# Graph attention layer: node rows fetched once per edge tile into a ring, column lists counted on chip, two macro buffers

## Chip, cores and metric

One core of one Trainium2 chip. The metric is device time of one execution in microseconds. The kernel before: 1252.72 us, the median of 3 runs (1251.4 to 1257.12). A change of less than 0.5% is about what a measurement of this kernel can't tell from none.

## What is computed

A graph attention layer on 6250 nodes and 100000 edges sorted by destination, 128 features, 8 heads of 16, then a residual and a normalization:

```python
hf = nfeat @ W_fc;  h = hf.reshape(N, 8, 16)
el = einsum(h, attn_l);  er = einsum(h, attn_r)
e  = leaky_relu(el[src] + er[dst], 0.2)
ex = exp(e - segment_max(e, dst)[dst])
agg = segment_sum(ex / segment_sum(ex, dst)[dst] * h[src], dst)
out = agg + bias + hf / (indeg + 1) + segment_sum(efeat @ W_e + b_e, dst) / max(indeg, 1)
result = layernorm(x + out)
```

`src` is random, so the rows `h[src]` have to be gathered from memory by index; `efeat` is read in order.

## The kernel before

Sizes: 128 edges make an edge tile (ET = 782 tiles), 128 nodes a node tile (NT = 49). An edge tile that crosses from one node tile to the next has to be used for both, so the work is a list of **columns**, each one pair of an edge tile and a node tile: COLS = 782 + 49 = 831, padded to 832. 16 columns (MC) make a **macro**; there are NM = 52. `ttab` holds the edge tile of each column, `ktab` its node tile, `btab` which of two PSUM banks it sums into; an engine loads 16 or 17 numbers of such a table into its registers with `columns(...)` and uses them as addresses.

The program has three parts.

*First stages* (lines 339 to 364, 422 to 440, 494 to 556, 698 to 769, 872 to 992). x (12 chunks of 4 node tiles and a tail) goes through a ring of XR = 4 buffers: load (ACT queue, L698), transpose (PE, L505), copy (ACT, L703), projection with W_fc and both attention vectors (PE, L515), copy to `stage` (ACT, L714) and er to its table (L715), store to `node_table` in DRAM (SP, L356). Row n of `node_table` is h of node n and its 8 el values, 136 words. Beside it the column lists are counted: the first destination of each tile is loaded as one row (L342), spread by PE, compared with 896 column numbers on DVE and summed (L898, L906), written to DRAM (L347) and read back as rows (L350), then masks are made and spread by PE and ACT (L554, L768). POOL gathers src and dst once per column (L434, 14 indirect DMAs).

*Macros* (52, in a hardware loop whose body holds three of them, since RING = 3). For each macro m:
- SP loads 16 blocks of edge features into `rows[:, r, c, 0:128]`, one DMA per column (`load_ef`, L372), once PE's sums of macro m - 3 have freed the place.
- POOL gathers, one indirect DMA per column, 128 rows of `node_table` into `rows[:, r, c, HF:ROW]` (`gather`, L452), by the indices that ACT copied to `src_now` (L756).
- DVE builds one-hot matrices `Sb` (edge by node, L1010), ACT widens them to float32 `S` (L801), PE turns them (L611) and ACT places them as `ST` (L778).
- A chain of small steps makes the running maximum of el per node and from it the exponents. It goes: ACT copies el of all 16 columns out of `rows` (`take_el`, L789); PE transposes (L597, L599); ACT (L791) and DVE (L1035) scan; PE spreads to nodes (L561) and, in `to_edges`, back to edges (L561); DVE makes the exponents (L1117 to L1133); ACT takes exp (`weights`, L796); DVE multiplies the gathered h with the weights in place (L1152, four instructions of 4 columns).
- PE sums the 16 columns into a PSUM pair, one float32 product of 265 columns each (`sums`, L577, L583), and DVE adds the pair to the accumulators (`add_in`, L1018).

The order on each engine is written by hand in `slot(u, ...)`: while macro u is weighted, macro u - 1 is summed and macro u + 1 is prepared.
- PE, slot u (L631): sums(u-1), turn_el(u+1), to_edges(u), turn_runs, turn_S, maxima_to_nodes(u+1).
- ACT, slot u (L803): stage_er(u) (16 copies with addresses from registers, L785), fac(u) (L807), take_el(u+1), place_ST(u+1, 0), weights(u), place_ST(u+1, 1), widen(u+1).
- DVE, slot u (L1057): maxima of u to fd (L1070 to L1108), add_in(u-1), run_maxima(u+1), exponents(u), rescale, products(u), masks(u+1), build(u+2), starts(u+2).

*End* (L385 to L418, 465 to 487, 658 to 692, 831 to 867, 1190 to 1272): 7 batches of 7 node tiles are normalized, transposed, multiplied with W_e and written.

```python
def take_el(m, r, round_g):                              # ACT, L787
    act.wait_ge(rows_gathered[r], round_g)
    nc.scalar.activation(el_now[:, :, :], rows[:, r, :, EX:ROW], ACT.Copy).then_inc(el_taken, 1)
```

Of the kernel before, what the change touches and what calls it, by code (L numbers as in the profile page):

```python
# [27 lines left out]
P = 128  # L28
# [27 lines left out]
def gat_layer(nc, x, src, dst, ef, w_fc, attn_l, attn_r, bias, w_e, b_e, out):  # L56
# [11 lines left out]
    ACT_BLOCKS = 3  # L68
    KD = NT
    RING = 3  # L70
# [7 lines left out]
    assert NM == 1 + RING * ((NM - 1) // RING) and MC * H == P  # L78
    XC = 4
    NXC = (NT - 1) // XC  # L80
    XR = 4
    assert NXC % XR == 0 and NXC * XC == NT - 1
# [4 lines left out]
    with ExitStack() as ctx:  # L87
# [8 lines left out]
        tk_dram = nc.dram_tensor("tk_dram", (2, CP), I32, kind="Internal").ap()  # L96
# [6 lines left out]
        ST = sb("ST", [P, MC, P], BF16)  # L103

# [5 lines left out]
        ones_row = sb("ones_row", [1, P])  # L110

        dlocT = sb("dlocT", [P, CP])
        lastT = sb("lastT", [P, CP])
        startT = sb("startT", [P, CP])
# [7 lines left out]
        zeros_b = sb("zeros_b", [P, P], BF16)  # L122

        src_now = sb("src_now", [P, RING, MC], I32)
        start_rep = sb("start_rep", [P, MC, H])
        el_now = sb("el_now", [P, MC, H])
# [29 lines left out]
        def scratch(first, places, words):  # L156
            return (acc[:, first:first + places * XC * words].rearrange("p (h c d) -> p h c d", h=places, c=XC),
                    first + places * XC * words)

        xin, used = scratch(0, XR + 1, D)  # L160
        xT, used = scratch(used, 2, P)
        at_stage = used
        stage, used = scratch(used, XR + 1, TW)
# [3 lines left out]
        W7 = NB * P  # L167

        def piece(n):
            return flat[:, MC * RS + n * W7:MC * RS + (n + 1) * W7]  # L170

        def piece_S(n, k=1):
            return flat_S[:, n * W7:(n + k) * W7]

        dcol_i = piece(0).bitcast(I32).rearrange("p (b e) -> p b e", e=P)
        scol_i = piece(1).bitcast(I32).rearrange("p (b e) -> p b e", e=P)
        dcol = piece(2).rearrange("p (b e) -> p b e", e=P)
        scol = piece(3).rearrange("p (b e) -> p b e", e=P)
        dloc = piece(4).rearrange("p (b e) -> p b e", e=P)
        lastc = piece(5).rearrange("p (b e) -> p b e", e=P)  # L180
        startc = piece(6).rearrange("p (b e) -> p b e", e=P)
        krow = piece(7)[0:1, :]
        stb = piece_S(0)
        cmp_t = [piece_S(1)] + [piece(n) for n in range(2, NB + 1)]
        first_i = piece_S(2)[0:1, :].bitcast(I32)
        tile_i = piece_S(3)[0:1, :].bitcast(I32)
        first_s = piece_S(4)[0:1, :]
        kmrow = piece_S(0, 3)[0:1, :].rearrange("p (a c) -> p a c", a=3)
        kmrow_b = piece_S(5)[0:1, :]
        sid_i = sb("sid_i", [P, NB], I32)  # L190
        sid = sb("sid", [P, NB])
        tcnt = sb("tcnt", [P, NB])
# [3 lines left out]
        k_i = sb("k_i", [P, NB], I32)  # L196
# [12 lines left out]
        ps_proj = [ps_main, [ps_e, ps_t]]  # L209
        el_t, start_t = ps_x[:, 0:P], ps_x[:, P:2 * P]  # L210
# [9 lines left out]
        ones_ready = sem("ones_ready")  # L220
        weights_loaded = sem("weights_loaded")
# [4 lines left out]
        x_loaded = [sem(f"x_loaded{n}") for n in range(XR + 1)]  # L226
# [3 lines left out]
        projection_copied = sem("projection_copied")  # L230
        rows_staged = sem("rows_staged")
        table_stored = [sem(f"table_stored{n}") for n in range(XR + 1)]
        pre_steps = sem("pre_steps")

        firsts_summed = sem("firsts_summed")
        firsts_spread = sem("firsts_spread")
        blocks_compared = sem("blocks_compared")
        counts_summed = sem("counts_summed")
        columns_counted = sem("columns_counted")
        src_gathered = sem("src_gathered")  # L240
        dst_gathered = sem("dst_gathered")
        tk_stored = sem("tk_stored")
        tk_loaded = sem("tk_loaded")
# [3 lines left out]
        mask_rows_ready = sem("mask_rows_ready")  # L247
        masks_spread = sem("masks_spread")
        masks_placed = sem("masks_placed")
        first_stages_done = sem("first_stages_done")  # L250

        indices_placed = sem("indices_placed")
        pool_waited = sem("pool_waited")
        rows_gathered = [sem(f"rows_gathered{n}") for n in range(RING)]
# [55 lines left out]
        x_f, hf_f = pairs(1)  # L310
        t_f, o_f = pairs(2)

        def table_S(n, words):
            return flat_S[:, n * BANK:n * BANK + words]

        den_f = table_S(0, NT * H).rearrange("p (k h) -> p k h", h=H)
        rden_f = table_S(1, NT * H)
        deg_f = table_S(2, NT * 2).rearrange("p (k c) -> p k c", c=2)

        node_f = table_S(3, NT * 3)  # L320
        sc_f = table_S(4, 2 * EB * 3).rearrange("p (n k c) -> p n k c", n=2, c=3)
        stat_f = table_S(5, 2 * 7 * EB).rearrange("p (n s k) -> p n s k", n=2, s=7)
        junk_f = flat_S[:, 6 * BANK:6 * BANK + EB * D].rearrange("p (k d) -> p k d", d=D)
        y_f = flat_S[:, 6 * BANK + EB * D:6 * BANK + 3 * EB * D].rearrange("p (n k d) -> p n k d", n=2, d=D)
# [8 lines left out]
        LOOPS = (NM - 2) // RING  # L333
        G16 = MC * 16

        @block.sync
        def _(sp):

# [9 lines left out]
            sp.dma_start(tk_dram[1, :].rearrange("(b p) -> p b", p=P), k_i[:, :]).then_inc(tk_stored, 16)  # L348
            sp.wait_ge(tk_stored, 32)
            sp.dma_start(ttab[:, :], tk_dram[0:1, :]).then_inc(tk_loaded, 16)  # L350
            sp.dma_start(ktab[:, :], tk_dram[1:2, :]).then_inc(tk_loaded, 16)

            with sp.Fori(0, NXC // XR) as i:
                for h in range(XR):
# [942 lines left out]
```

## Time and profile before

| | us |
|---|---|
| median of 3 runs | 1252.72 |
| the profiled execution, its own time | 1250.2 |
| its span, first to last instruction | 1248.3 |
| busy: PE 828.0, DVE 723.3, ACT 426.8, POOL 867.8 | |

How to read the views: all times are us from the start of the span, one execution. In a timeline each line has start, duration, engine, line of the kernel, operation, output <- input, how many instructions were merged, and in brackets how long the engine sat idle before and what ended that. "PEld" is the weight load of PE; "SPq" and "ACTq" are the queues that issue DMAs. "issue" names idle time that ended with nothing the profile shows, such as an engine's own register and branch instructions. The duration of an indirect DMA on POOL is POOL's work to write its descriptors, not the transfer.

### The profile page before, as it was taken

The page shows a single profiled execution, that of the slowest core. Times are in us where ns is not written, and L with a number is a line of the kernel's source. Part 1 is how long each engine was busy: PE and PEld are TensorE (multiplying, and loading weights), DVE is VectorE, ACT ScalarE, POOL GpSimd, SP SyncE. Part 2 cuts the span into 40 slices and gives each one's busy share as a digit, 9 for nine tenths or more (in the row PEclk, how much of TensorE's full clock was granted, in tenths as well). Part 3 has the DMA queues.
Part 4 walks back from the last instruction along what each step waited for, and adds up shares of the span by engine and source line. Part 5 has one row for each costly group of instructions (what it writes and reads, how often), then busy time and mean ns, then how long its engine had stood idle before and what let it go on. Part 6 is the DMA issues. An engine that isn't in the chain of part 4 may idle for free. (4 is left out here: it accounts for less than half of the span.)

```text
span 1248.3 us, 29746 instructions
## 1 busy us (share of the span) xinstructions
PE 828.0 (66%) x8230; PEld 690.0 (55%) x8231; DVE 723.3 (58%) x2204; ACT 426.8 (34%) x1509; POOL 867.8 (70%) x874
## 2 busy tenths in 40 slices
PE   4625676776676777767676666676776676765773
PEld 3514565665565655555565555555665555554663
DVE  3553646464646565655556565646474747464695
ACT  3522424232323333232324242424242424232176
POOL 1377777777777777777777777777777777771362
PEclk9856676777777868877878788787888787876987
DMA  3953343434343434434444434343444343433053
GB/s 61 208 144 90 89 118 94 121 97 116 92 118 92 120 94 115 117 95 100 112 105 106 108 103 124 88 115 94 117 102 113 88 124 88 123 87 71 17 147 88
DMA packets 182442, 131.08 MB, mean 105 GB/s; under 512 B 30284, under 2 KB 168798, under 8 KB 182336
## 3 DMA queue, kind: packets, MB, share of 16 engines
q0 software_dynamic: 27072, 58.91, 20.6%
q1 hardware_dynamic: 148928, 68.05, 19.9%
q10 hardware_dynamic: 6336, 3.15, 1.1%
q14 instruction: 92, 0.75, 0.2%
q8 instruction: 14, 0.23, 0.1%
HBM read 123.38 MB, written 6.61 MB: 104 GB/s over the span
## 5 line engine op out<-in xcount | busy, mean ns | idle before, releaser
L452 POOL DMA_INDIRECT rows<-node_table,src_now x832 | 814.6, 979 | 269.8 <-issue 237.7
L583 PE MATMUL ps_pair<-rows,S 128*128 128x265 f32 x1664 | 488.1, 463 | 0.0
L583 PEld LDWEIGHTS ps_pair<-rows,S 128*128 128x128 f32 x1664 | 388.3, 237 | 87.6
L1018 DVE TENSOR_TENSOR acc<-acc,ps_pair 128x265 f32 x104 | 44.8, 431 | 261.5 <-PE ps_pair L583 253.5
L1152 DVE TENSOR_TENSOR rows<-rows 128x512 f32<-128x512 f32 x208 | 131.6, 695 | 15.1 <-ACT rows L796 13.1
L577 PE MATMUL ps_pair<-Sb,zeros_b 128*128 128x265 bf16 x52 | 20.0, 384 | 179.9 <-issue 155.2
L778 ACT ACTIVATE ST<-ps_st 128x1024 bf16<-128x1024 bf16 x104 | 105.6, 1017 | 97.1 <-PE ps_st L611 79.2
L789 ACT ACTIVATE el_now<-rows 128x128 f32<-128x128 f32 x52 | 16.9, 326 | 353.5 <-DMA rows<-node_table,src_now 353.5
L1010 DVE TENSOR_TENSOR Sb<-iota_row,dlocT 128x512 bf16<-128x512 f32 x208 | 130.5, 685 | 0.0
L599 PE MATMUL ps_x<-ident,el_now 128*128 128x128 f32 x52 | 18.9, 364 | 151.1 <-ACT el_now L789 151.1
L577 PEld LDWEIGHTS ps_pair<-Sb,zeros_b 128*128 128x128 bf16 x52 | 5.4, 103 | 184.8 <-issue 160.3
L599 PEld LDWEIGHTS ps_x<-ident,el_now 128*128 128x128 f32 x52 | 7.7, 149 | 169.2 <-ACT el_now L789 169.2
L785 ACT ACTIVATE nodes<-er_parts 128x24 f32 x832 | 99.4, 231 | 0.0
L801 ACT ACTIVATE S<-Sb 128x2048 f32<-128x2048 bf16 x52 | 99.0, 1904 | 0.0
L807 ACT ACTIVATE fac<-fd 128x8 f32<-128x8 f32 x52 | 10.8, 209 | 252.1 <-DVE fd L1108 252.1
L1035 DVE TENSOR_TENSOR_SCAN runmax<-startS,ps_x 128x128 f32<-128x128 f32 x52 | 21.9, 421 | 127.7 <-ACT startS L791 71.3
L561 PE MATMUL ps_f<-V,Sb 128*128 128x9 bf16 x2496 | 73.3, 169 | 18.1 <-DVE V L1054 18.1
L561 PE MATMUL ps_t<-nodes,ST 128*128 128x16 bf16 x2496 | 80.3, 190 | 5.3 <-DVE nodes L1098 5.3
L561 PEld LDWEIGHTS ps_f<-V,Sb 128*128 128x128 bf16 x2496 | 69.9, 99 | 24.4 <-DVE V L1054 24.0
L561 PEld LDWEIGHTS ps_t<-nodes,ST 128*128 128x128 bf16 x2496 | 75.6, 100 | 11.7 <-issue 5.9
L611 PE MATMUL ps_st<-ident_b,Sb 128*128 128x128 bf16 x832 | 72.1, 256 | 0.0
L611 PEld LDWEIGHTS ps_st<-ident_b,Sb 128*128 128x128 bf16 x832 | 68.9, 120 | 1.6
(186 smaller groups left out, 896.6 us busy)
## 6 DMA issues: line engine op xcount, KB each, us to landing
rows<-edge_attr SPq DMA_DIRECT2D x832, 64.0 KB
rows<-node_table,src_now POOLq DMA_INDIRECT x832
node_table<-acc SPq DMA_DIRECT2D x12, 272.0 KB, 4.7
acc<-x ACTq DMA_DIRECT2D x12, 256.0 KB, 5.3
rows<-x SPq DMA_DIRECT2D x6, 448.0 KB, 4.8
rows<-node_table SPq DMA_DIRECT2D x6, 448.0 KB, 6.4
out<-S SPq DMA_DIRECT2D x6, 448.0 KB, 3.3
rows<-x SPq DMA_DIRECT2D x1, 384.0 KB
```

The lines of the kernel that those rows point to most:

```text
L452: nc.gpsimd.indirect_dma_start(out=rows[:, r, c, HF:ROW], out_offset=None, in_=node_table[:, :], in_offset=bass.IndirectOffsetOnAxis(ap=sr ...
L561: last = nc.tensor.matmul(o, one_hot, part, start=s == 0, stop=s == 2)
L577: nc.tensor.matmul(ps_main[1][:, 0:ROW], zeros_b[:, :], Sb[:, r, 0:3, :] .rearrange("p c n -> p (c n)")[:, 0:ROW], start=True, stop=False, ...
L583: nc.tensor.matmul(o, S[:, r, c, :], rows[:, r, c, 0:ROW], start=c == 0, stop=True, skip_group_check=True).then_inc(columns_summed, 1)
L599: nc.tensor.transpose(el_t, el_now[:, :, :].rearrange("p c h -> p (c h)"), ident[:, :]).then_inc(el_turned, 1)
L611: last = nc.tensor.transpose(ps_st[h][:, :].bitcast(BF16)[:, a * P:(a + 1) * P], Sb[:, r, h * (MC // 2) + a, :], ident_b[:, :])
L778: nc.scalar.activation(ST[:, h * (MC // 2):(h + 1) * (MC // 2), :].rearrange("p c n -> p (c n)"), ps_st[h][:, :].bitcast(BF16), ACT.Copy). ...
L785: nc.scalar.activation(nodes3[:, :, H:2 * H, c], er_parts[:, :, bass.ds(ks[c] * H, H)], ACT.Copy).then_inc(er_staged, 1)
L801: nc.scalar.activation(S[:, r, :, :], Sb[:, r, :, :], ACT.Copy).then_inc(onehots_widened, 1)
L1010: nc.vector.tensor_tensor(Sb[:, r, q * QC:(q + 1) * QC, :], iota_row[:, :].unsqueeze(1).to_broadcast([P, QC, P]), dlocT[:, cols].unsqueeze ...
L1018: return nc.vector.tensor_tensor(a, a, ps_main[bank_][:, 0:ROW], ALU.add)
L1152: nc.vector.tensor_tensor(a, a, rows[:, r, cs, EX:ROW].unsqueeze(3).to_broadcast([P, QC, H, DH]), ALU.mult).then_inc(products_ready, 1)
```

## The change

The gathered rows no longer go to the place of a column. One indirect DMA per **edge tile** (782) brings them to a ring `G` of GR = 64 tiles; the columns read them there by an address from a new table `gtab`. POOL's code is a straight line. The indices are read from the whole transposed `srcT`; `src_now` is gone. el is copied per column to a double `el_now`.

```diff
-    RING = 3
+    RING = 2
+    GR = 64
+    GQ = 4
+    LEAD = 8
 # POOL
-            def gather(m, r, first):
-                ...
-                        nc.gpsimd.indirect_dma_start(
-                            out=rows[:, r, c, HF:ROW], out_offset=None, in_=node_table[:, :],
-                            in_offset=bass.IndirectOffsetOnAxis(ap=src_now[:, r, c:c + 1], axis=0)).then_inc(rows_gathered[r], 16)
+            def landed(q):
+                pool.wait_ge(rows_gathered[q % GQ], q // GQ * (GQ * 16) + min(GQ, ET - q * GQ) * 16)
+                pool.sem_inc(quarters_landed, 1)
+            for t in range(ET):
+                if t >= GR and t % LEAD == 0:
+                    i = t // LEAD - (GR // LEAD - 1)
+                    pool.wait_ge(products_ready, pool.value_load(ptab[0:1, i:i + 1], min_val=LEAD, max_val=COLS))
+                    pool.sem_inc(pool_waited, 1)
+                nc.gpsimd.indirect_dma_start(
+                    out=G[:, t % GR * TW:(t % GR + 1) * TW], out_offset=None, in_=node_table[:, :],
+                    in_offset=bass.IndirectOffsetOnAxis(ap=srcT[:, t:t + 1], axis=0)).then_inc(rows_gathered[t // GQ % GQ], 16)
+                if t % GQ == GQ - 1 and t > GQ:
+                    landed(t // GQ - 1)
 # ACT
-            def take_el(m, r, round_g):
-                act.wait_ge(rows_gathered[r], round_g)
-                nc.scalar.activation(el_now[:, :, :], rows[:, r, :, EX:ROW], ACT.Copy).then_inc(el_taken, 1)
+            def take_el(m, r):
+                gs = columns(ENG.Activation, gtab, m, MC, GMAX)
+                act.wait_ge(quarters_landed, act.value_load(dtab[0:1, bass.ds(m, 1)], min_val=1, max_val=NQ))
+                for c in range(MC):
+                    last = nc.scalar.activation(el_now[:, r, c, :], G[:, bass.ds(gs[c] + D, H)], ACT.Copy)
+                last.then_inc(el_taken, 1)
                 act.wait_ge(el_turned, m + 1)
                 nc.scalar.activation(startS[:, :], start_t, ACT.Copy).then_inc(starts_placed, 1)
-                indices(m + RING, r)
 # DVE
                 dve.wait_ge(edge_weights_ready, u + 1)
-                for q in range(Q):
-                    cs = slice(q * QC, (q + 1) * QC)
-                    a = rows[:, r, cs, HF:EX].rearrange("p c (h d) -> p c h d", d=DH)
-                    nc.vector.tensor_tensor(a, a, rows[:, r, cs, EX:ROW].unsqueeze(3).to_broadcast([P, QC, H, DH]),
+                gs = columns(ENG.DVE, gtab, u, MC, GMAX)
+                for c in range(MC):
+                    nc.vector.tensor_tensor(rows[:, r, c, HF:EX].rearrange("p (h d) -> p h d", d=DH),
+                                            G[:, bass.ds(gs[c], D)].rearrange("p (h d) -> p h d", d=DH),
+                                            rows[:, r, c, EX:ROW].unsqueeze(2).to_broadcast([P, H, DH]),
                                             ALU.mult).then_inc(products_ready, 1)
```

PE waits for `products_ready` in steps of 4 as before. `rows`, `S` and `Sb` have two places in place of three, the hardware loops hold two macros in place of three, and SP loads edge features into a place once PE's sums of macro m - 2 have freed it. The zero product of L577 takes its right side from `zeros_b`.

First stages: all of x is loaded at once into `acc` (6 DMAs on ACT's queue, 6 and the tail on SP's), `stage` holds all 49 node tiles, and one ACT copy per pair of tiles takes h, el and er together; er is copied to its table by DVE afterwards. The first destinations are loaded by partition (two DMAs), one DVE compare of 128 x 1792 makes `upto`, and PE counts with bf16 products, once as a column and once as a row over all partitions, so the two stores and two loads through DRAM, the spreading of the masks and their six ACT copies are gone. src is loaded in order and transposed; only dst is gathered by index (7).

```diff
+            for b in range(NB):
+                o = (ps_x, ps_f)[b // 4][:, b % 4 * P:(b % 4 + 1) * P]
+                last = nc.tensor.matmul(o, ones_b[:, :], upto[:, b, 0:P], start=True, stop=b == 0)
+                if b > 0:
+                    last = nc.tensor.matmul(o, ones_b[:, :], upto[:, b - 1, P:2 * P], start=False, stop=True)
+            last.then_inc(rows_counted, 1)
...
+            pool.wait_ge(tables_ready, 1)
+            pool.wait_ge(src_placed, 2)
+            pool.wait_ge(table_stored, (NXC + 1) * 16)
```

SP waits for all first stages before its first edge features. In the end, x and h are loaded to `G` once all products are made (before: once macro 49 was summed), so they no longer need `rows`.

## Rows read from the trace of the kernel before

**Rows 1.** The page, part 1: busy time, share and instructions of each engine
```profile
PE 828.0 (66%) x8230; PEld 690.0 (55%) x8231; DVE 723.3 (58%) x2204; ACT 426.8 (34%) x1509; POOL 867.8 (70%) x874
```
**Rows 2.** Groups by line: busy us, mean ns of one, idle before and its releasers
```profile
L452 POOL DMA_INDIRECT rows<-node_table,src_now x832 | 814.6, 979 | 269.8 <-issue 237.7 <-PE ps_pair L583 32.0
```
**Rows 3.** Timeline, one macro in the middle, POOL
```profile
704.04 0.94 POOL L452 DMA_INDIRECT rows<-node_table,src_now  x1 [0.30 <-issue]
705.29 1.22 POOL L452 DMA_INDIRECT rows<-node_table,src_now  x1 [0.30 <-issue]
```
**Rows 4.** Waits from 100 to 1100 us: who for whom, total, times, longest
```profile
ACT el_now L789 <- DMA rows<-node_table,src_now: 322.3, 49, 9.7
...
PE ps_x L599 <- ACT el_now L789: 127.9, 49, 13.6
```
**Rows 5.** Timeline, the same macro, the other engines
```profile
701.81 0.32 ACT L796 ACTIVATE rows<-zd 128x128 f32<-128x128 f32 x1
...
702.23 2.54 DVE L1152 TENSOR_TENSOR rows<-rows 128x512 f32<-128x512 f32 x4 [0.49 <-ACT rows L796]
...
702.91 1.91 ACT L801 ACTIVATE S<-Sb 128x2048 f32<-128x2048 bf16 x1
...
704.71 1.91 ACT L785 ACTIVATE nodes<-er_parts 128x24 f32 x16
...
707.00 0.40 PE L577 MATMUL ps_pair<-Sb,zeros_b 128*128 128x265 bf16 x1 [4.03 <-issue]
...
711.35 0.17 DVE L1108 TENSOR_TENSOR fd<-fl 128x8 f32<-128x8 f32 x1
711.55 0.21 ACT L807 ACTIVATE fac<-fd 128x8 f32<-128x8 f32 x1 [4.92 <-DVE fd L1108]
...
718.30 0.33 ACT L789 ACTIVATE el_now<-rows 128x128 f32<-128x128 f32 x1 [6.54 <-DMA rows<-node_table,src_now]
718.68 0.14 PEld L599 LDWEIGHTS ps_x<-ident,el_now 128*128 128x128 f32 x1 [1.81 <-ACT el_now L789]
```
**Rows 6.** Timeline of SP's queue before the first edge features
```profile
56.51 0.43 SPq L362 DMA_DIRECT2D be_b<-b_e  x1
58.36 0.89 SPq L372 DMA_DIRECT2D rows<-edge_attr  x2
```
**Rows 7.** Timeline, DVE, and the sums of one macro in four
```profile
517.17 0.28 DVE L1140 TENSOR_TENSOR acc<-acc,fac 128x128 f32 x1
...
517.37 0.16 DVE L1142 TENSOR_TENSOR acc<-acc,fac 128x8 f32 x1
...
519.93 0.28 PE L577 MATMUL ps_pair<-Sb,zeros_b 128*128 128x265 bf16 x1 [1.38 <-DVE rows L1152]
```
**Rows 8.** Timeline of the first stages and the first macro
```profile
8.06 0.42 DVE L879 TENSOR_REDUCE w_sb<-wa 128x16 f32<-128x256 f32 x1
...
27.45 0.60 PE L505 MATMUL ps_st<-ident,acc 128*128 128x128 f32 x4
...
28.87 0.60 PE L505 MATMUL ps_st<-ident,acc 128*128 128x128 f32 x4
...
43.72 0.40 ACT L714 ACTIVATE acc<-ps_pair 128x272 f32<-128x272 f32 x1 [13.61 <-DMA node_table<-acc]
...
55.19 0.28 SPq L359 DMA_DIRECT2D node_table<-acc  x1
...
59.80 0.94 POOL L452 DMA_INDIRECT rows<-node_table,src_now  x1 [16.49 <-issue]
...
78.94 0.95 POOL L452 DMA_INDIRECT rows<-node_table,src_now  x1 [0.30 <-issue]
...
82.20 0.47 PE L599 MATMUL ps_x<-ident,el_now 128*128 128x128 f32 x1 [13.12 <-ACT el_now L789]
```
**Rows 9.** Timeline at the end of the macros
```profile
1126.75 0.94 POOL L452 DMA_INDIRECT rows<-node_table,src_now  x1 [0.30 <-issue]
...
1132.45 0.48 PE L599 MATMUL ps_x<-ident,el_now 128*128 128x128 f32 x1 [5.04 <-ACT el_now L789]
```

More of the change, by code:

```diff
@@ L184, in gat_layer @@
[L184 to L192, printed above, removed]
+        dcol = piece(1).rearrange("p (b e) -> p b e", e=P)
+        dloc = piece(2).rearrange("p (b e) -> p b e", e=P)
@@ L465, in biases @@
+            for q in range(ET // GQ - 1, NQ):
+                landed(q)
             def biases(b, h, first):
@@ L492, in _ @@
             pe.wait_ge(ones_ready, 1)
-            pe.wait_ge(firsts_summed, 1)
-            nc.tensor.matmul(ps_x[:, 0:ET // 2], ones_row[:, :], first_s[:, 0:ET // 2], start=True, stop=True)
-            nc.tensor.matmul(ps_f[:, 0:ET // 2], ones_row[:, :], first_s[:, ET // 2:2 * (ET // 2)],
-                             start=True, stop=True).then_inc(firsts_spread, 1)
-            pe.wait_ge(weights_joined, 1)
-            def turn_x(c, h, tiles, loaded):
-                pe.wait_ge(x_loaded[h], loaded)
-                for a in range(tiles):
-                    last = nc.tensor.transpose(ps_st[h % 2][:, a * P:(a + 1) * P], xin[:, h, a, :], ident[:, :])
-                    last.then_inc(x_turned, 1)
@@ new lines, in project @@
+            def project(c):
+                pe.wait_ge(x_placed, c + 1)
+                for a in range(XC if c < NXC else 1):
+                    if a % 2 == 0 and c >= 2:
+                        pe.wait_ge(rows_staged, c * 2 - 4 + a // 2 + 1)
+                    o = ps_proj[c % 2][a // 2][:, (a % 2) * WC:(a % 2) * WC + WC]
+                    nc.tensor.matmul(o, xT[:, c % 2, a, :], w_sb[:, 0:WC], start=True, stop=True).then_inc(projection_done, 1)
+            turn_x(0)
+            turn_x(1)
@@ new lines, in _ @@
+            pe.wait_ge(weights_joined, 1)
+            project(0)
+            pe.wait_ge(tiles_compared, 1)
+            for b in range(NB):
+                last = nc.tensor.matmul(count_col[:, b:b + 1], upto[:, b, 0:P], ones_b[:, 0:1], start=True, stop=b == 0)
+                if b > 0:
+                    last = nc.tensor.matmul(count_col[:, b:b + 1], upto[:, b - 1, P:2 * P], ones_b[:, 0:1], start=False, stop=True)
+            last.then_inc(columns_counted, 1)
+            pe.wait_ge(src_cast, 1)
@@ L530, in turn_table @@
+            last.then_inc(rows_counted, 1)
+            for c in range(2, NXC + 1):
+                if c < NXC:
+                    turn_x(c + 1)
+                project(c)
             def turn_table(table, banks):
@@ L745, in place_tables @@
+            turned(0)
+            turned(1)
+            results(0)
+            for c in range(1, NXC + 1):
+                if c < NXC:
+                    turned(c + 1)
+                results(c)
             def place_tables(n, table, banks):
@@ L1161, in slot @@
                 if ahead:
-                    build(u + 2, rnn)
+                    build(u + 2, r)
                     starts(u + 2)
```

510 lines of the change are left out of this document (235 added, 275 removed).

## The prediction

> **What bounds the kernel now.** I read the busy shares first [rows 1]: POOL leads with 70% and no engine is full, so shares alone don't tell. The groups by line give POOL's content [rows 2]: 832 indirect gathers, 979 ns each, with 0.32 us before each that nothing external ends. Their timeline [rows 3] shows a gather each 1.25 us (0.94 and 0.30), with a longer one now and then; over the whole list it is (814.6 + 269.8 - 16.5 of first wait) / 832 = 1.28 us. 16 of them are 20.5 us, and that is the pace of a macro: the transposes of el stand at 82.20 for macro 0 and at 1132.45 for macro 51 [rows 8, 9], 1050.3 us for 51 periods, **20.6 us each**. The waits [rows 4] say the same from the other side: ACT waits 322.3 / 49 = 6.6 us per macro for gathered rows, and PE waits for ACT's copy of them (127.9 - 13.6) / 48 = 2.4 us.
>
> So POOL sets the pace, and the slacks behind it are the key to the change: 2.4 us on the circle through PE, 6.6 us on the one through DVE and ACT. Without POOL the macro would take 20.5 - 2.4 = 18.1 us. In the timeline of one macro [rows 5] both circles can be followed from the weights (exp ends 702.13): PE starts its sums at 707.0, while DVE makes its products, builds, and reaches fd at 711.52; ACT is free for el at 711.76 and stands until 718.30.
>
> **POOL.** 782 gathers in place of 832 at 1.28 us: 1001 us in place of 1065, or 15.04 x 1.28 = 19.25 us per macro. Its gaps of 0.30 us are equal whether a wait for PE is in them or not, so one wait and increment per 4 gathers (there are as many now, at another place), and one table value per 8, cost nothing as long as the 0.94 us cover them. The new wait for landing looks one group back: 4 gathers or 5.0 us. Landing took 1.9 us at most for gather 16 (79.89 to 81.8, 82.20 less ACT's 0.33 [rows 8]) and 4.4 at the end (1127.69 to 1132.1 [rows 9]); both fit. Ring G holds 64 tiles; when macro u+1's el is taken, at most 15 x 2 + 7 tiles are in use and some 8 more by granularity, so POOL can run about 19 tiles, 24 us, ahead.
>
> **DVE.** The products become 16 instructions of 128 elements. The same form follows its predecessor after 0.20 us, L1140 to L1142 [rows 7]: 3.2 us, where the four of now take 2.46 up to the next; +0.75. Ahead of them and behind the wait for the weights stand 16 table loads, in the open. Their price: on SP, 0.43 us of issue end at 56.94 and the first feature load follows at 58.36 after one passed wait and 16 loads [rows 6], at most 1.42 us, 89 ns each. The trace bounds it differently on the engines: PE's 17 loads fit in less than 1.4 to 2.1 us before L577 in [rows 7]; ACT's 16 before L785 are issued after the exp's queue entry and fit under the 2.6 us from 702.13 to 704.71 [rows 5]. I take SP's 1.42, which is the only uncovered one; range from 0.7 (half) to 2.6. The Trainium skill (DMA: Bandwidth & Descriptors, Latency and other measured facts) puts a tensor load's floor at about 600 ns, unrolled by four to spread it. Were each load 0.6 us, 16 would take 9.6 us on SP; the 1.42 us there exclude that, so the loads overlap, and I go by the row.
>
> **ACT.** After fac, 17 loads (1.5 us), a wait against a register (0.1, my estimate, as a fraction of the same loads), then 16 copies. L785 has 16 such copies with register addresses in 1.91 us [rows 5]; the one copy they replace takes 0.33. +1.6, so 3.2 us in all. The other 16 loads (stage_er) stay hidden under widen's 1.9 us. `indices`, 0.2 us, goes; the copy behind it waited for PE anyway, nothing gained.
>
> **The two circles.** DVE and ACT: 20.5 - 6.6 = 13.9 without POOL, plus 0.75 + 1.42 + 3.2 = **19.3 us**. PE: 18.1 us; its first four products come 1.4 + 0.2 later (1.42 + 0.8 against 0.62) but it starts 4.9 us after the weights for another reason, the 4.03 us before L577 [rows 5]; in one macro of four it starts after 2.3, as in [rows 7], which still covers the products. In three of four macros PE is a little longer than its mean, so the larger of the two circles averages a little over 19.3; I take **19.45 us**. POOL at 19.25 then just keeps ahead, and its ring decouples it. Three things are within 1.4 us of one another: gaining on one is not worth more than the next allows.
>
> The double buffers: features of a place are loaded after the sums of m - 2, that is from 15 us behind the weights; they are needed a macro and more later, 16 issues take half a period. No term. `build(u+2)` overwrites a one-hot that PE and ACT read a slot earlier. No term. 50 gathers less relieve the DMA engines, which aren't the limit.
>
> **First stages.** Now the first gather starts at 59.80, behind the last store of the table (55.19 [rows 8]), so a store takes 4.6 us. The table is late through its ring: ACT stood 13.6 us for a store at 43.72. That is gone. A chunk moves at 1.42 us when nothing holds it (27.45 to 28.87), 13 chunks 18.5 us; weights are there at 8.5. Lower bound 8.5 + 18.5 + 4.6 = 32; upper bound 50 by twice the pace at half clock, with the counting on PE between. I take 41, since PE now counts and turns src among the first chunks: 19 us earlier. Gather 1 to 16 took 20.1 us (59.80 to 79.89) and el followed; now quarter 3 is told only behind gather 20: 25.5, and 1 us more for the copies. Transpose of el of macro 0: 41 + 25.5 + 1 = **67.5** in place of 82.2.
>
> **Sum.** Macro 51: 67.5 + 51 x 19.45 = 1059.5 (POOL's last gather: 41 + 1001 = 1042, ahead). From there to the end, now 1248.3 - 1132.45 = 115.9 us; the last two macros bring DVE's 0.75 + 1.42 once on the chain: 118. Later loading of x and h hides behind the last two sums. Span 1177.5; the profiled execution has 1.9 over its span (1250.2 against 1248.3), so 1179.4, and the median of the runs is 2.5 above it: **1182 us**.
>
> **Rivals.**
> *POOL still sets the pace (B).* If loads cost less than SP's row or overlap with the instructions ahead of them, both circles drop below 19.25. Then macro 51 follows the last gather, 1042 + 2 + 3 = 1047, the end is at 1165 and the time 1169. For it: engines queue ahead, and none shows a gap by loads under cover. Against: both new groups of loads stand behind a wait.
>
> *Register loads take POOL's place (C), slower.* Place: ACT's 17 loads between fac and el, DVE's 16 between weights and products. Price at the upper bounds of the trace: 2.6 / 16 = 0.16 each, so 33 x 0.075 = 2.4 us more per macro: 21.8. 67.5 + 51 x 21.8 + 118 + 4.4 = 1302 us. It decides from 20.7 us per macro on, (1246.5 - 4.4 - 118 - 67.5) / 51, that is from 128 ns per load on. Or the same through anything of 1.3 us in the open on that circle.
>
> *Instruction supply (D).* PE stands 4.03 us before L577 in three macros of four and 1.38 in the fourth [rows 5, 7]; the same instructions, so 2.7 us are neither loads nor waits. If DVE or ACT, whose bodies grow by 16 loads and a dozen instructions, get such a stall once per turn of two macros in the open, it is 1.35 per macro: 20.8, 1251 us, no change. The Trainium skill (Runtime: NRT & Kernel Launch, Instruction fetch mechanics) states that a taken branch to code outside a small window has to wait for a fetch; the rows have a stall of that kind on PE but don't show its cause.
>
> *It doesn't run ahead (E).* If landing under load takes over 5 us, POOL stops at each group and rows are told late; 1 us per group is 195 us, 1300 and more. The 1.9 us of the first macros speak against it.
>
> **How the numbers follow.** The forecast (1160 to 1215, by the first gather at 32 to 50 and a load at 50 to 105 ns) 0.5; B 0.17; C 0.2, a fifth of it short of its point; D 0.08; E 0.05. Faster by over 0.5% (below 1246.5): 0.5 + 0.17 + 0.04 = 0.71; within: 0.08; slower 0.21. The range for 8 in 10 reaches from 1155, POOL's pace with an early start, to 1275, part of the way into C.
>
> **What would show it.** Right: first gather near 41, 782 gathers at 1.25 to 1.28 us; periods of el near 19.5; before the first of the el copies no long wait for DMA but a gap of some 1.5 us of "issue" after fac, the same gap on DVE ahead of the products, and products 0.20 us apart. PE then waits for ACT at its el transpose in most macros, by less than 2 us. B: ACT still waits for DMA. C: both "issue" gaps above 2 us and POOL waiting for DVE's products. D: such gaps in every second macro only. E: POOL waits for DMA. Wrong from the root: a fourth wait on the circle that this trace, where POOL covers it, can't show.

## The result and the profile after

| | before | after | forecast |
|---|---|---|---|
| median | 1252.62 (4 runs, 1251.4 to 1257.12) | **1286.92** (4 runs, 1279.54 to 1296.3) | 1182 (1155 to 1275) |
| profiled execution, its span | 1250.2, 1248.3 | 1294.1, 1292.3 | 1179.4, 1177.5 |

The changed kernel takes 1.027 of the time of before (95% interval 1.018 to 1.036). It is slower by 2.7%, where 5.6% faster was forecast, and outside the range; whether by more than 2%, the interval leaves open. Its runs also lie further apart, 17 us, than those of before, 6 us. TensorE's granted clock is not the reason: it was 0.746 to 0.754 in the four runs, but the kernel before took 1251.1 us in a run at 0.746 and 1249.2 us in one at 0.799.

The page of the changed kernel, its busy line and the groups that answer to [rows 1], [rows 2] and [rows 4] (busy us, mean ns of one, idle before and its releasers):

```profile
PE 829.7 (64%) x8240; PEld 700.3 (54%) x8241; DVE 763.7 (59%) x2829; ACT 490.8 (38%) x2195; POOL 939.8 (73%) x825
...
POOL 36%; issue 29%; DVE 10%; PE 8%; DMA 5%; ACT 4%; DVEq 3%; POOLq 2%; ACTq 1%; SPq 0%
...
L472 POOL DMA_INDIRECT G<-node_table,srcT x782 | 890.5, 1139 | 251.0 <-issue 227.8
...
L1129 DVE TENSOR_TENSOR rows<-G,rows 128x128 f32<-128x128 f32 x832 | 173.7, 284 | 87.0 <-issue 87.0
```

POOL issues 50 gathers fewer and is busy 72 us longer. Its idle time is the same 0.32 us per gather, so it waits for nobody: the gathers themselves take 1139 ns in place of 979. The chain that ended last runs over POOL for 36% of the span. ACT says the same from its side, in the waits from 100 to 1150 us (who for whom, total, times, longest):

```profile
PE ps_x L613 <- ACT el_now L768: 167.6, 47, 7.9
ACT el_now L768 <- POOLq L465: 158.2, 40, 6.6
...
DVE rows L1129 <- issue: 80.2, 48, 1.8
```

In 40 macros ACT still waits 4.0 us for POOL's word that rows have landed (L465), where the forecast had POOL just ahead of everybody. Where the 160 ns come from is seen only gather by gather. The timeline of the changed kernel, in order of time:

```profile
38.83 0.94 POOL L472 DMA_INDIRECT G<-node_table,srcT  x1 [12.51 <-DMA node_table<-acc]
...
57.60 0.95 POOL L472 DMA_INDIRECT G<-node_table,srcT  x1 [0.30 <-issue]
...
60.51 0.21 ACT L768 ACTIVATE el_now<-G 128x8 f32 x1 [23.66 <-POOLq L465]
...
62.60 0.94 POOL L472 DMA_INDIRECT G<-node_table,srcT  x1 [0.31 <-issue]
62.70 0.47 PE L613 MATMUL ps_x<-ident,el_now 128*128 128x128 f32 x1 [19.36 <-ACT el_now L768]
...
742.38 0.94 POOL L472 DMA_INDIRECT G<-node_table,srcT  x1 [0.30 <-issue]
742.88 3.32 DVE L1129 TENSOR_TENSOR rows<-G,rows 128x128 f32<-128x128 f32 x16 [1.72 <-issue]
743.62 0.96 POOL L472 DMA_INDIRECT G<-node_table,srcT  x1 [0.30 <-issue]
744.89 4.93 POOL L472 DMA_INDIRECT G<-node_table,srcT  x1 [0.30 <-DMA G<-node_table,srcT]
746.12 0.22 DVE L976 TENSOR_SCALAR kf_rep<-kmask 128x128 f32 x1
746.25 0.21 DVE L976 TENSOR_SCALAR kb_rep<-kmask 128x128 f32 x1
746.39 2.49 DVE L988 TENSOR_TENSOR Sb<-iota_row,dlocT 128x512 bf16<-128x512 f32 x4
...
748.79 0.22 DVE L981 TENSOR_SCALAR start_rep<-startT 128x128 f32 x1
750.06 0.17 DVE L1048 TENSOR_SCALAR absent<-ps_f 128x16 f32<-128x16 f32 x1 [1.05 <-issue]
750.13 0.94 POOL L472 DMA_INDIRECT G<-node_table,srcT  x1 [0.30 <-issue]
...
1163.07 4.73 POOL L472 DMA_INDIRECT G<-node_table,srcT  x1 [0.30 <-DMA G<-node_table,srcT]
...
1172.40 1.81 ACT L768 ACTIVATE el_now<-G 128x8 f32 x16 [1.48 <-issue]
1174.26 0.33 PE L613 MATMUL ps_x<-ident,el_now 128*128 128x128 f32 x1 [1.09 <-ACT el_now L768]
```

Most gathers take 0.94 to 0.96 us, as before. The one of 744.89 takes **4.93 us**: it starts amid DVE's sixteen products and ends at 749.82, 0.81 us after DVE has got through products, masks, `build` and `starts` without a gap (749.01). 39 of the 782 gathers are held like that (called held from here on: over 1.5 us), 3.3 to 5.5 us each, 181.7 us in all. They share one end: 6.95 to 7.02 us after their macro's first product, whenever they began. 32 of them began amid the products, nearly all in step with a product's boundary, 1.4, 1.6, 1.8, 2.0, 2.2 or 2.4 us behind the first; the other 7 began 3.5 to 3.7 us behind it, when the products had ended (3.4) and the masks ran or had just ended. The other 743 average (890.5 - 181.7) / 743 = 0.954 us. The held ones thus cost 39 x (4.66 - 0.954) = 145 us on the engine that sets the pace. None of the 832 gathers of before took over 1.5 us; beside the same part of a macro, with four products of 512 in place of sixteen of 128 [rows 5], the timeline of the kernel before has

```profile
702.44 1.29 POOL L452 DMA_INDIRECT rows<-node_table,src_now  x1 [0.30 <-issue]
...
704.69 0.35 DVE L998 TENSOR_SCALAR kf_rep<-kmask 128x128 f32 x1
704.82 0.28 DVE L998 TENSOR_SCALAR kb_rep<-kmask 128x128 f32 x1
```

a little stretched, on both engines, but not held. The time can now be balanced against the forecast: el of macro 0 is turned at 62.70 (67.5 forecast), that of macro 51 at 1174.26, 51 periods of 21.80 us (19.45), and 118.0 us follow (118). -4.8 + 51 x 2.35 + 0 = +115 us, the whole of 1292.3 - 1177.5. Everything missed lies in the period.

### The profile page after: what moved, and what is told of

The parts are those of the page before. It is cut to its first block, busy times and chain, and to the rows that moved or that the text cites. A ratio compares the mean times of both kernels' runs of the same rounds, so it can differ in the third digit from the quotient of the medians.

```text
span 1292.3 us, 33079 instructions
## 1 busy us (share of the span) xinstructions
PE 829.7 (64%) x8240; PEld 700.3 (54%) x8241; DVE 763.7 (59%) x2829; ACT 490.8 (38%) x2195; POOL 939.8 (73%) x825
## 3 DMA queue, kind: packets, MB, share of 16 engines
q1 hardware_dynamic: 151206, 70.01, 19.3%
## 4 chain that ended last, share of the span: by engine, by line
POOL 36%; issue 29%; DVE 10%; PE 8%; DMA 5%; ACT 4%; DVEq 3%; POOLq 2%; ACTq 1%; SPq 0%
POOL G L472 36%; DMA G<-node_table,srcT 4%; DVE rows L1129 3%; PE ps_t L576 3%; DVEq L342 2%; POOLq L470 2%; ACT el_now L768 2%; PE ps_pair L597 1%; DVE Sb L988 1%; ACT ST L755 1%; PE ps_st L625 1%; DVE rows L1203 1%; PE ps_x L613 1%; DMA attn_b<-attn_r 1%; PE ps_pair L524 1%
## 5 line engine op out<-in xcount | busy, mean ns | idle before, releaser
L472 POOL DMA_INDIRECT G<-node_table,srcT x782 | 890.5, 1139 | 251.0 <-issue 227.8
L1129 DVE TENSOR_TENSOR rows<-G,rows 128x128 f32<-128x128 f32 x832 | 173.7, 284 | 87.0 <-issue 87.0
L768 ACT ACTIVATE el_now<-G 128x8 f32 x832 | 95.9, 201 | 211.0 <-POOLq L465 196.0
L592 PE MATMUL ps_pair<-zeros_b 128*128 128x265 bf16 x52 | 20.4, 393 | 183.8 <-DVE rows L1129 182.4
L1013 DVE TENSOR_TENSOR_SCAN runmax<-startS,ps_x 128x128 f32<-128x128 f32 x52 | 21.8, 420 | 174.0 <-ACT startS L771 173.9
L592 PEld LDWEIGHTS ps_pair<-zeros_b 128*128 128x128 bf16 x52 | 5.4, 104 | 188.7 <-DVE rows L1129 186.9
L625 PE MATMUL ps_st<-ident_b,Sb 128*128 128x128 bf16 x832 | 85.9, 285 | 0.0
L625 PEld LDWEIGHTS ps_st<-ident_b,Sb 128*128 128x128 bf16 x832 | 81.8, 136 | 2.3
L576 PEld LDWEIGHTS ps_f<-V,Sb 128*128 128x128 bf16 x2496 | 72.5, 102 | 13.6 <-DVE V L1032 13.1
```

What stands on the lines that cost most here:

```text
L472: nc.gpsimd.indirect_dma_start(out=G[:, t % GR * TW:(t % GR + 1) * TW], out_offset=None, in_=node_table[:, :], in_offset=bass.IndirectOffs ...
L576: last = nc.tensor.matmul(o, one_hot, part, start=s == 0, stop=s == 2)
L625: last = nc.tensor.transpose(ps_st[h][:, :].bitcast(BF16)[:, a * P:(a + 1) * P], Sb[:, r, h * (MC // 2) + a, :], ident_b[:, :])
L768: last = nc.scalar.activation(el_now[:, r, c, :], G[:, bass.ds(gs[c] + D, H)], ACT.Copy)
L1129: nc.vector.tensor_tensor(rows[:, r, c, HF:EX].rearrange("p (h d) -> p h d", d=DH), G[:, bass.ds(gs[c], D)].rearrange("p (h d) -> p h d", ...
```

## The experiments

Theory A: DVE's long unbroken run of short instructions with two inputs in SBUF holds POOL's writing of descriptors. Rivals: reading the ring G or addresses from registers does it; the masks and `starts` behind the products do it; the straight-line POOL code with its waits does it; or register loads (C of the prediction) make the time. Each run stands beside runs of the kernel before that were taken with it. e1, e2 and e6 make their products in place in `rows`, whose h part is filled with ones once: they do not read the gathered h, so the output lacks it, and DVE's 16 loads per macro drop out too, while count, size and place of all other work stay.

**e1_products4.** Products in four instructions of 512, as before the change.

```diff
-                for c in range(MC):
-                    nc.vector.tensor_tensor(rows[:, r, c, HF:EX].rearrange("p (h d) -> p h d", d=DH),
-                                            G[:, bass.ds(gs[c], D)].rearrange("p (h d) -> p h d", d=DH),
...
+                for q in range(Q):
+                    cs = slice(q * QC, (q + 1) * QC)
+                    a = rows[:, r, cs, HF:EX].rearrange("p c (h d) -> p c h d", d=DH)
+                    nc.vector.tensor_tensor(a, a, rows[:, r, cs, EX:ROW].unsqueeze(3).to_broadcast([P, QC, H, DH]),
+                                            ALU.mult).then_inc(products_ready, QC)
```

> Part of the computation is changed: the products multiply rows in place (filled with ones at the start) in four instructions of 512 elements, as in the kernel before, and do not read the ring G; el is still read from G. Theory A (a run of sixteen short two-input DVE instructions keeps POOL's gather from its port until the first pause of DVE, 6.95 us after the first product): the 39 gathers of 3.3 to 5.5 us vanish, the mean gather falls from 1139 ns to about 980, a macro takes 19 to 19.5 us, time 1165 to 1190 us. Rival B (the masks and starts behind them, whose form with a bf16 source is new, hold the port): the long gathers stay, time 1260 to 1290. Rival C (POOL's own straight-line code or its new waits stall it): long gathers stay as they are.

**e2_products16_rows.** Sixteen of 128 as in the change, but in place and at constant addresses.

```diff
-                    nc.vector.tensor_tensor(rows[:, r, c, HF:EX].rearrange("p (h d) -> p h d", d=DH),
-                                            G[:, bass.ds(gs[c], D)].rearrange("p (h d) -> p h d", d=DH),
...
+                    a = rows[:, r, c, HF:EX].rearrange("p (h d) -> p h d", d=DH)
+                    nc.vector.tensor_tensor(a, a, rows[:, r, c, EX:ROW].unsqueeze(2).to_broadcast([P, H, DH]),
```

> Part of the computation is changed: as the run with four products, but in sixteen instructions of 128 elements, in place in rows, addresses constant. It separates count and length of the products from their reading G by register. Theory A: the long gathers stay (30 to 45 of them, ends near 6.95 us after the first product), time 1265 to 1300 us. If the read of G itself (the buffer that POOL's descriptors point to) were the cause: they vanish, 1165 to 1195 us. Rivals B and C: they stay.

e1: 1178.29 us (1177.36 to 1178.38), 0.942 of before (0.939 to 0.944), no gather held. e2: 1313.12 us, 1.052 (1.047 to 1.056), 41 held, 198.3 us, again ending 6.95 us after the first product. e2 lies 13 us above its expected range, and 26 us above the changed kernel, though it does less on DVE. In the profiled executions the difference is 14 us, and its held gathers cost as much more: 198.3 - 41 x 0.956 = 159 us against 145. Pages of e1, then e2:

```profile
L472 POOL DMA_INDIRECT G<-node_table,srcT x782 | 774.0, 990 | 250.6 <-issue 224.3
```
```profile
L472 POOL DMA_INDIRECT G<-node_table,srcT x782 | 906.4, 1159 | 250.6 <-issue 235.9
```

The two differ in the number and length of the products alone; neither reads G, and neither loads addresses on DVE in the open (its idle time before all products is 12.9 and 20.1 us, against 87.0 in the changed kernel). So G, register addresses and DVE's loads are out as causes, and 135 us hang on 16 x 128 against 4 x 512.

**e3_masks_starts_on_act.** The masks and `starts` go from DVE's run to ACT, behind `widen`.

```diff
# ACT, behind widen(u + 1)
+                    masks(u + 1)
+                if ahead:
+                    starts(u + 2)
# DVE, behind products(u)
-                    masks(u + 1)
...
-                    starts(u + 2)
```

> The two masks and the starts of each macro are made by ACT in its idle time behind widen, not by DVE; same results. Rival B (these one-input DVE instructions hold the port): long gathers vanish, time 1160 to 1190 us. Theory A: a gather caught in the products is still held, but to the first pause, which stays at the end of the build and so comes about 0.5 us sooner: time 1260 to 1285.

1258.85 us, 1.009 (1.005 to 1.012), 1 us below the expected range. 29 gathers held, 4.48 us in the mean, and all end at 6.55 us: 0.4 us sooner, as DVE's work up to the end of `build` has become shorter by that. Without masks and `starts` the run of products and `build` still holds. But all 29 began amid the products: of the 12 gathers that began 3.5 to 3.8 us behind the first product none was held (1.1 to 1.3 us), where it was 7 of 9 in the changed kernel. So the masks have a part in catching gathers too; `build` alone behind the products caught none.

**e4_pause_after_products.** DVE waits for its own last product, behind `products(u)` and ahead of `masks(u + 1)`.

```diff
+                dve.wait_ge(products_ready, (u + 1) * MC)
                 if begin:
                     masks(u + 1)
```

> One wait of DVE for its own last product stands between products and masks, so that DVE pauses for some 0.1 us there; same results. Theory A: a held gather is freed at that pause, 3.4 us after the first product and not at 6.95, so long gathers last 1.3 to 2.4 us, their number stays, POOL's list shortens by 39 x 3.5 = 120 us or more than the circle of DVE and ACT lets through: time 1175 to 1200 us. Rival B: no change in the long gathers, time 1275 to 1300. Rival C: no change.

1239.49 us, 0.990 (0.987 to 0.993). 31 are held, but for 2.2 us in the mean: each ends 4.14 us after the first product. Its timeline, around a held one:

```profile
505.15 3.32 DVE L1129 TENSOR_TENSOR rows<-G,rows 128x128 f32<-128x128 f32 x16 [1.46 <-issue]
505.79 1.07 POOL L472 DMA_INDIRECT G<-node_table,srcT  x1 [0.30 <-issue]
507.17 2.12 POOL L472 DMA_INDIRECT G<-node_table,srcT  x1 [0.31 <-issue]
508.62 0.23 DVE L976 TENSOR_SCALAR kf_rep<-kmask 128x128 f32 x1 [0.15 <-DVE rows L1129]
508.76 0.22 DVE L976 TENSOR_SCALAR kb_rep<-kmask 128x128 f32 x1
508.90 2.49 DVE L988 TENSOR_TENSOR Sb<-iota_row,dlocT 128x512 bf16<-128x512 f32 x4
```

The products end at 508.47, DVE stands for 0.15 us, and the gather ends at 509.29, 0.82 us after them. A pause of 0.15 us saves 47 us over the kernel. So the instructions don't block one by one; a run of them does, and a gap of 0.15 us is enough to let POOL in.

The time missed its expected range, 1175 to 1200 us, by 39 us, and POOL is not the reason: its last gather starts at 1086.46, 32 us before el of macro 51 is turned (1118.65). The period is 20.68 us, 0.89 longer than that of e5 (below), which has the same loads and products. Of this 0.15 is the pause itself and 0.63 a gap on DVE that has grown. The waits from 100 to 1150 us have, in the changed kernel and then in e4:

```profile
DVE absent L1048 <- issue: 26.3, 23, 1.4
```
```profile
DVE absent L1048 <- issue: 57.2, 24, 2.8
```

`absent` is the first instruction of a slot, and these gaps stand in every second macro, where DVE's loop of two macros turns (e4's timeline: 389.59, `[2.53 <-issue]`). This is D of the prediction, smaller than priced: 1.14 us a turn in the changed kernel, 0.6 per macro. In e4 it is 2.4 us a turn; why it doubled there is not shown. The gap does not occur in e1 and e6, with four and eight products; it occurs 23 times in each other kernel with sixteen products and the loop of two, 24 in e4.

**e5_weights_in_psum.** ACT writes exp to PSUM for the products and a second time to `rows` for PE's sums. The products keep their count, length, addresses and loads; one of their inputs is no longer in SBUF. All work is done.

```diff
+                pe.wait_ge(edge_weights_placed, m + 1)
...
+                nc.scalar.activation(ps_e[:, 0:P], zd[:, :], ACT.Exp).then_inc(edge_weights_ready, 1)
...
-                                     ACT.Exp).then_inc(edge_weights_ready, 1)
+                                     ACT.Exp).then_inc(edge_weights_placed, 1)
...
-                                            rows[:, r, c, EX:ROW].unsqueeze(2).to_broadcast([P, H, DH]),
+                                            ps_e[:, c * H:(c + 1) * H].unsqueeze(2).to_broadcast([P, H, DH]),
```

> ACT writes exp twice, to PSUM for the products of DVE and to rows for PE's sums; the sixteen products then have one input in SBUF and one in PSUM; same results. Theory A in its narrower form (the held gather needs two SBUF inputs in the run of short instructions): no long gather, mean gather below 1000 ns, periods of el 19.5 to 20, time 1178 to 1200 us. Rival A2 (any unbroken run of short DVE instructions holds the gather, whatever its inputs): 30 or more long gathers ending near 7 us after the first product, time 1270 to 1300.

1192.72 us (1191.37 to 1194.13), 0.952 (0.951 to 0.954); no gather is held. The page of e5:

```profile
L473 POOL DMA_INDIRECT G<-node_table,srcT x782 | 758.9, 971 | 257.4 <-issue 229.8
...
L1132 DVE TENSOR_TENSOR rows<-G,ps_e 128x128 f32<-128x128 f32 x832 | 169.1, 279 | 82.6 <-issue 82.6
```

DVE's time is that of the changed kernel, to 5 ns per product; POOL's is 132 us shorter. This shows that the second input in SBUF is needed for the hold. It is so even for gathers that begin behind the products: in e5, 28 began 3.5 to 3.8 us behind the first product, beside the end of the same masks and the first of `build`, and none took over 1.45 us. What POOL no longer costs, DVE's loop turn partly does: from one first product to the next e5 takes 20.39 us where the loop turns and 19.20 where it doesn't (means of macros 4 to 47). The Trainium skill (SBUF — State Buffer, Who interferes with whom) states that a DVE instruction with two inputs in SBUF contends with a GpSimd instruction that reads SBUF, over a pair of ports that the two share; e5 against the changed kernel agrees. It also infers that `tensor_tensor` doesn't stall the writing of descriptors, and what it tells of blocking, for DVE's two-port modes, is a hold for the whole of one instruction. Here `tensor_tensor` does stall it, and one gather stands through 13 instructions in a row (744.89: six products, two masks, four of `build`, `starts`), so the measurement decides.

**e6_products8_rows.** As e1 and e2, with eight products of 256.

```diff
-                for q in range(Q):
-                    cs = slice(q * QC, (q + 1) * QC)
+                for q in range(MC // 2):
+                    cs = slice(q * 2, (q + 1) * 2)
```

(against e1)

> Part of the computation is changed: as the run with four products, but eight instructions of two columns, in place in rows. Theory A, if the hold depends on the instruction's length (a gather must fall in step with the boundaries between them): some long gathers between the 0 of four and the 41 of sixteen, 5 to 25, time 1185 to 1250 us. If length has a threshold between 256 and 512 elements: 30 to 40, 1250 to 1290. If it lies between 128 and 256: none, about 1180.

1205.44 us, 0.965 (0.959 to 0.971), between e1 and e2: 16 held, and none of them begins within the products, though 50 gathers did, later than 1.3 us behind the first. Its timeline:

```profile
326.28 2.77 DVE L1131 TENSOR_TENSOR rows<-rows 128x256 f32<-128x256 f32 x8 [0.17 <-ACT rows L775]
...
327.82 1.04 POOL L472 DMA_INDIRECT G<-node_table,srcT  x1 [0.30 <-issue]
328.97 0.22 DVE L976 TENSOR_SCALAR kf_rep<-kmask 128x128 f32 x1
...
329.17 3.53 POOL L472 DMA_INDIRECT G<-node_table,srcT  x1 [0.30 <-issue]
...
331.65 0.22 DVE L981 TENSOR_SCALAR start_rep<-startT 128x128 f32 x1
```

All sixteen start 2.88 or 2.89 us after the first product, amid the masks (128 elements), and end 0.83 us behind `starts`. Held gathers number 41, 16 and 0 with products of 128, 256 and 512. Products of 128 caught gathers; products of 256 and 512 caught none, and with 256 the masks behind them did. Whether the masks would catch one behind products of 512 can't be told: in e1 and in the kernel before, only 12 and 4 gathers began beside them, all in their first instants (by 2.49 us) and none beside the second mask, where the sixteen of e6 began.

**e7_loads_early.** The register loads go ahead of the wait: ACT's 17 ahead of the one for fac, DVE's 16 ahead of the one for node values.

```diff
+                if begin:
+                    gs = columns(ENG.Activation, gtab, u + 1, MC, GMAX)
+                    told = act.value_load(dtab[0:1, bass.ds(u + 1, 1)], min_val=1, max_val=NQ)
...
+                gs = columns(ENG.DVE, gtab, u, MC, GMAX)
...
-                gs = columns(ENG.DVE, gtab, u, MC, GMAX)
```

> Only the order is changed: ACT loads its 17 table values before it waits for fac, DVE its 16 before it waits for the values at the edges; same results. Theory A: POOL's list with its held gathers is what the macros wait for, so taking some 2.9 us per macro off the circle of DVE and ACT moves little: time 1260 to 1290 us, periods of el 21.3 to 22. Rival C of the prediction (the loads are what costs the time): periods fall by 1.3 us or more, time below 1225.

1280.53 us (1264.98 to 1293.09) beside 1252.55 of before; four runs 28 us apart, which overlap with those of the changed kernel (1279.54 to 1296.3). 33 gathers are held. DVE's idle time before the products falls from 87.0 to 24.0 us, so the loads were there as forecast, but taking them away gains at most a small part of the 105 us that are missing, while POOL is held. Rival C falls as the cause.

**e8_psum_and_loads_early.** e5 and e7 together.

```diff
+                nc.scalar.activation(ps_e[:, 0:P], zd[:, :], ACT.Exp).then_inc(edge_weights_ready, 1)
...
+                    gs = columns(ENG.Activation, gtab, u + 1, MC, GMAX)
```

> Both edits together; same results. Theory A: no long gathers, and the circle of DVE and ACT falls below POOL's pace, so POOL's 782 gathers of 1.26 to 1.28 us set the time: last gather near 1035 us, periods of el near 19.1, time 1155 to 1172 us. Rival (the circle through PE is the longer one): no faster than the run with the weights in PSUM alone.

**1164.99 us** (1163.96 to 1166.52), 0.930 (0.929 to 0.932) of before: the fastest, 122 us below the changed kernel, with all work done. The page of e8:

```profile
L473 POOL DMA_INDIRECT G<-node_table,srcT x782 | 757.9, 969 | 250.7 <-issue 232.0
...
L1135 DVE TENSOR_TENSOR rows<-G,ps_e 128x128 f32<-128x128 f32 x832 | 169.1, 279 | 14.4 <-ACT ps_e L776 11.8
```

With the hold gone, moving the loads is worth 1192.7 - 1165.0 = 28 us; with it, 1286.9 - 1280.5 = 6, less than the runs of either differ among themselves. POOL now sets the pace at (757.9 + 250.7 - 12.5 of first wait) / 782 = 1.27 us a gather; ACT waits for its rows again (3.0 us, 32 times).

**e9_before_products16.** The kernel before, with one edit: its products in place as sixteen of 128.

```diff
-                for q in range(Q):
-                    cs = slice(q * QC, (q + 1) * QC)
-                    a = rows[:, r, cs, HF:EX].rearrange("p c (h d) -> p c h d", d=DH)
+                for c in range(MC):
+                    a = rows[:, r, c, HF:EX].rearrange("p (h d) -> p h d", d=DH)
...
+                    if c % QC == QC - 1:
+                        last.then_inc(products_ready, 1)
```

> The kernel before the change, with its four products of 512 elements written as 16 of 128 elements, in place, with the same results; nothing else differs: its POOL code, its ring-free destination and its waits stay. Theory A (a long run of short products with both inputs in SBUF holds POOL's gathers, whatever the rest of the change): gathers of 3 to 5 us appear here too, 20 to 45 of them, where this kernel had none over 1.5 us; as POOL sets this kernel's time, the time goes up by 4 to 12%, to 1300 to 1400 us. Rival B (the hold needs another part of the change: gathers that run back to back from straight-line code, or the ring): no gather over 1.6 us, the products cost DVE 0.8 us more and are covered by POOL, 1250 to 1262 us.

1350.37 us, 1.079 of before (1.071 to 1.086). The page of e9 has `L452` at 898.6 us, 84 over [rows 2]; 25 gathers are held, 122.1 us. Its timeline, around one:

```profile
613.91 1.90 DVE L1151 TENSOR_TENSOR rows<-rows 128x128 f32<-128x128 f32 x9
614.51 4.94 POOL L452 DMA_INDIRECT rows<-node_table,src_now  x1 [0.30 <-issue]
...
615.99 2.50 DVE L1010 TENSOR_TENSOR Sb<-iota_row,dlocT 128x512 bf16<-128x512 f32 x4
618.40 0.23 DVE L1003 TENSOR_SCALAR start_rep<-startT 128x128 f32 x1
618.53 0.18 DVE L1070 TENSOR_SCALAR absent<-ps_f 128x16 f32<-128x16 f32 x1
618.62 0.17 DVE L1072 TENSOR_TENSOR m_old<-carry,kmask 128x8 f32<-128x8 f32 x1
...
619.75 0.94 POOL L452 DMA_INDIRECT rows<-node_table,src_now  x1 [0.30 <-issue]
```

None of the ring, the register addresses, the straight-line code or the landing waits is here, and the hold is: the product's shape alone brings it. The gather again ends 0.82 us after `starts` (618.63, 619.45), though here DVE goes on without a gap; what follows is small and begins with inputs in PSUM. The changed kernel has both cases: 19 of its 39 held gathers end like this while DVE goes on, in the macros where its loop doesn't turn. So a gap frees a gather (e4), but the usual end of the hold is not a gap: it is the end of `starts`, or in e3 of `build`.

## Why the prediction was wrong

**The step that failed** is the POOL term: "782 gathers in place of 832 at 1.28 us: 1001 us in place of 1065, or 15.04 x 1.28 = 19.25 us per macro". It took a gather's duration as its own. Measured are (890.5 + 251.0 - 12.5) / 782 = 1.44 us, and 21.80 us per macro. Without held gathers the same code gives 15.04 x (0.954 + 0.305) = 18.9 us, and the hold adds 145 / 52 = 2.8. Where the hold is taken away, 1.28 is right: 1.29 in e1, 1.28 in e5, 1.27 in e8. The same omission is in DVE's term: products in sixteen were priced by what they cost DVE (+0.75 us), not by what DVE's shorter instructions do to POOL. The rows had a trace of it: the gathers of 1.22 and 1.29 us lie beside products and `build`, and [rows 3] was read as "a longer one now and then".

**The rest of the sum held, but for a term of 0.6 us.**
- The loads and the circle: 1.4 us of open loads on DVE at each macro (the "issue" before L1129: 80.2 / 48 = 1.7 with what was there before), against 1.42 forecast. e5, which keeps the change's loads and products and adds a second exp, takes 19.79 us per macro, 0.34 over the forecast of 19.45: 19.20 in the macros without a loop turn, where the forecast had the circle at 19.3, and 20.39 with one. The sum had put that turn at nothing. e5's median, 1193, is 11 us above 1182; e8's, with the loads off the circle, 17 below it.
- First gather 38.83 (41); el of macro 0 4.8 us sooner than forecast (62.70 against 67.5). Quarter 3 is told behind gather 20 in POOL's program, but ACT began on its el at 60.51, before gather 20 started at 62.60 and 2.0 us after gather 16 ended (57.60 + 0.95): here POOL's queue passed the wait and the increment ahead of the engine's gathers, so their place behind gather 20 cost nothing. That term was 3 us too high; the tail 118.0 (118).
- In the changed kernel POOL never waited for products or for landing, so E falls. It did not run ahead either, as it set the pace; with the hold gone it does: in e5 its last gather starts 30 us before el of macro 51 (1041.39, 1071.77), and it waited for products up to 3.9 us.
- D is there at less than half its price. The gaps of the loads stand in all macros, but the one before `absent`, 1.14 us, in every second: 0.6 per macro against 1.35. Where POOL sets the pace it is covered; e5 shows it in the open. Whether instruction supply is its cause is not shown.
- Rival B's time, 1169, is nearly what e8 reaches, 1165, though by moving the loads and not by their being cheap: last gather 1033 (1042), el of macro 51 at 1044.5 (1047).

**The rivals for slower had the wrong mechanism.** C named the sign, and its 21.8 us per macro is the measured figure, but by chance: e7 takes its cause away and moves the time by 6 us, within the spread. "Wrong from the root" was foreseen as a fourth wait on the circle that POOL covers; it was no wait but POOL itself. A rule of the Trainium skill that DVE's two-input instructions contend with GpSimd (the page and section named at e5) would have been the rival to price. The trace of before bounds it only at 512 elements, 1.29 - 0.94 = 0.35 us for the gather of 702.44 beside the products, and 1.46 - 0.94 = 0.52 for its longest; nothing in it shows 4 us.

**Open.** Why short instructions catch a gather and long ones do not is not shown; only the count by length is. Nor is what picks the gathers: in the changed kernel none of the 50 that began in the first 1.29 us of the products was held, and 32 of the 59 that began later, within them. Gathers are also caught beside the masks, behind products with both inputs in SBUF (5 of 7 in the changed kernel, 16 of 29 in e6), but none of 14 in e5, and not behind e4's pause, where 5 began beside them; why is open. PE's 4 us before its sums, 4.03 in [rows 5], are 4.53 at 746.82 in the changed kernel, now named after DVE's products; as those began 3.9 us earlier, that isn't the cause, and no run looked for it. The gaps come in the same order of four macros, some 1.9, 4.05, 4.5 and 4.05 us, in the changed kernel and in e1, e2 and e6.

## What to carry to other kernels

Where GpSimd writes descriptors for gathers and sets the pace, its time depends on the shape of what DVE does beside it: cutting four two-input instructions into sixteen (e1 to e2) cost DVE 0.8 us per macro and POOL 2.5. Look at single gathers in the timeline, not at their mean, and line their ends up with the other engines; a common end tells who holds them. To split such instructions safely, put one input into PSUM; a gap in DVE's run shortens the hold but did not remove it (e4). Take loads off the circle only after that. When two engines may each set the pace, look for gaps in every second or third macro too, where a loop turns: a mean over all macros hides them.

## What the runs showed of the hardware

- A gather of 0.94 us lasts up to 5.54 us beside an unbroken run of DVE instructions that begins with short products with both inputs in SBUF; it ends 0.81 to 0.83 us after the run's `starts` (after `build` in e3), whether DVE then pauses or goes on with inputs in PSUM. Caught were 39, 41, 29, 33 and 25 in the five kernels with products of 128 elements and no gap (the changed one, e2, e3, e7, e9), 16 with 256, all of them in the masks behind the products, none with 512 and none with one input in PSUM (e5, e8).
- A pause of 0.15 us in that run cut a held gather from 4.66 to 2.21 us (e4).
- Loads of registers from a table cost some 1.4 us for 16 on DVE (all but the wait for ACT of the 1.46 at 505.15 in e4) and 1.48 for 17 on ACT (1172.40) in the open, 87 to 89 ns each as on SP [rows 6]; ahead of a wait they cost nothing that shows (e8).
- DVE stood 1.04 to 1.32 us, in the mean, at the turns of its loop of two macros in the kernels with sixteen products and no gap, 2.39 us in e4, and not at all with four or eight products (e1, e6).
